# Fewer warming products, both sequences normalised first, and a direction's weights moved in whole rows on one queue

**Trace summary.** How to read it: one execution, slowest core, us unless ns; L and a number is a source line. 1 busy time by engine, 2 the same in 40 slices (tenths; PEclk the granted TensorE clock), 3 DMA queues, 4 the chain that set the end, 5 groups by cost and what they waited for, 6 DMA issues and landing times.

```text
span 139.2 us, 2576 instructions; the slowest of 8 cores (137.9 to 139.2 us)
## 1 busy us (share of the span) xinstructions
PE 131.8 (95%) x709; PEld 109.2 (78%) x709; DVE 118.0 (85%) x271; ACT 96.0 (69%) x203; POOL 95.0 (68%) x138
## 2 busy tenths in 40 slices
PE   5979999999999999699999999999999999999991
PEld 4656777888898899488888888888888888888880
DVE  2675699779768359995999999999999999999982
ACT  0449894387676987574989778977888698566540
POOL 4479164746796870079799897879878979882230
PEclk9999999999999999999999999999999999999999
DMA  3899312300743430002533223412330300000002
GB/s 80 204 257 296 108 18 105 115 0 10 185 149 113 122 109 0 0 0 68 160 113 99 40 94 113 113 23 90 115 113 13 105 0 0 0 2 5 0 5 75
DMA packets 5937, 11.19 MB, mean 80 GB/s; under 512 B 1058, under 2 KB 2850, under 8 KB 5922
## 3 DMA queue, kind: packets, MB, share of 16 engines
q1 hardware_dynamic: 5072, 9.97, 25.8%
q10 hardware_dynamic: 850, 1.05, 2.6%
HBM read 10.76 MB, written 0.26 MB: 79 GB/s over the span
## 4 chain that ended last, share of the span: by engine, by line
PE 82%; DVE 10%; POOL 3%; ACT 2%; issue 1%; DVEq 0%; POOLq 0%; ACTq 0%
PE bank L1005 12%; PE bank L1007 12%; PE bank L1006 11%; PE bank L1268 8%; PE bank L1262 8%; PE bank L1263 7%; PE bank L970 4%; PE bank L1016 4%; PE bank L1017 4%; DVE arena L784 3%; POOL arena L443 2%; PE bank L1110 2%; PE bank L1101 1%; PE bank L1046 1%; ACT L588 1%; PE bank L1031 1%
## 5 line engine op out<-in xcount | busy, mean ns | idle before, releaser
L391 POOL TENSOR_TENSOR w_lo<-w_stage,w_hi 128x384 fp32r<-128x384 f32 (+1 forms) x46 | 47.4, 1039 | 15.5 <-ACT w_hi L489 15.5
L1005 PE MATMUL bank<-x_hi,w_hi 128*128 128x512 f32 (+1 forms) x114 | 40.7, 357 | 1.7 <-DVE arena L784 1.4
L456 POOL TENSOR_TENSOR h_lo<-arena,h_hi 128x208 fp32r<-128x208 f32 (+1 forms) x45 | 30.8, 697 | 14.2 <-DVE arena L877 8.4
L1007 PE MATMUL bank<-x_lo,w_hi 128*128 128x512 f32 (+1 forms) x114 | 39.5, 346 | 0.0
L1006 PE MATMUL bank<-x_hi,w_lo 128*128 128x512 f32 (+1 forms) x114 | 39.5, 346 | 0.0
L634 ACT ACTIVATE h_hi<-arena 128x512 fp32r<-128x512 f32 x46 | 28.4, 632 | 8.7 <-DVE arena L955 6.1
L955 DVE TENSOR_TENSOR arena<-arena,bank 128x512 f32<-128x512 f32 x44 | 28.8, 675 | 0.0
L934 DVE TENSOR_TENSOR h_lo<-arena,h_hi 128x304 fp32r<-128x304 f32 (+1 forms) x44 | 28.5, 668 | 0.3 <-ACT h_hi L634 0.3
L626 ACT ACTIVATE arena<-bank 128x512 f32<-128x512 f32 x34 | 20.3, 596 | 9.9 <-PE bank L1007 9.8
L1005 PEld LDWEIGHTS bank<-x_hi,w_hi 128*128 128x128 f32 x114 | 21.5, 189 | 5.5 <-issue 2.5
L891 DVE TENSOR_TENSOR arena<-bank,arena 128x512 f32<-128x512 f32 x34 | 23.1, 681 | 1.8 <-PE bank L1007 1.7
(11 more groups left out here) (150 smaller groups left out, 164.1 us busy)
## 6 DMA issues: line engine op xcount, KB each, us to landing
w_stage<-in_wall SPq DMA_DIRECT2D x22, 384.0 KB, 3.2
arena<-in_wc SPq DMA_DIRECT2D x2, 192.0 KB, 5.4
arena<-in_wc ACTq DMA_DIRECT2D x1, 384.0 KB, 7.3
arena<-in_wc ACTq DMA_DIRECT2D x1, 256.0 KB, 6.2
w_stage<-in_wall SPq DMA_DIRECT2D x1, 224.0 KB, 5.1
arena<-in_x SPq DMA_DIRECT2D x1, 128.0 KB, 2.5
arena<-in_x ACTq DMA_DIRECT2D x1, 128.0 KB, 2.9
arena<-in_wc ACTq DMA_DIRECT2D x1, 128.0 KB, 5.6
```

The costliest lines, as they stand in the source:

```text
L391: pool.tensor_tensor(parts(w_lo[:, at], i), parts(staged(i), i), parts(w_hi[:, at].bitcast(F32), i), ALU.subtract).then_inc(wlo_ready, 1)
L456: pool.tensor_tensor(h_lo[q % NH][:, own], h[:, own], h_hi[q % NH][:, own].bitcast(F32), ALU.subtract).then_inc(lop_ready, 1)
L1005: pe.matmul(o, wk[0], hi, start=first, stop=False)
L1007: return pe.matmul(o, wk[0], lo, start=False, stop=final)
```

**Old kernel.**

| | before |
|---|---|
| median time | 141.15 us |
| the profiled execution, its own time | 140.97 us |
| span of that execution, slowest core | 139.2 us (all cores 137.9 to 139.2) |
| granted TensorE clock, each core | 1.0 (one core 0.999) |
| TensorE matmul busy | 131.8 us, 95% |
| VectorE busy | 118.0 us, 85% |
| ScalarE busy | 96.0 us, 69% |
| GpSimd busy | 95.0 us, 68% |
| chain that ended last | PE 82%, DVE 10%, POOL 3%, ACT 2%, issue 1% |
| DMA | 11.19 MB in 5937 packets |

**Computes.**

```python
# x: [16, 256, 128]
x = x + mixer(layernorm(x))
x = x + experts(layernorm(x))       # 64 routed experts of 88, top 8, and a shared one of 176

def mixer(x):
    xn = rmsnorm(x, norm_w)
    out_f = mamba2(xn[..., :64], f_weights)                 # forward direction
    out_b = flip(mamba2(flip(xn[..., 64:]), b_weights))     # backward direction
    return x + concat(out_f, out_b) @ op_w.T + op_b

def mamba2(u):
    z, xBC, dt = split(u @ in_w.T)                          # gate z, x|B|C, time step
    xBC = silu(conv_b + sum(xp[:, k:k + l, :] * conv_w[:, k] for k in range(4)))
    dt = softplus(dt + dt_bias); dA = exp(-exp(A_log) * dt)
    y = scan(dA, dt * x, B, C) + x * D
    return rmsnorm(y * silu(z)) * gnorm_w @ outp_w.T
```

**Modification.** Eight products on zeros instead of twelve come first, and 1, 1 and 1 instead of 0, 1 and 2 stand before and behind the two turnings. VectorE normalises both sequences ahead of the copy of `few_ps`. The projection, the gate's weights and the taps of a direction lie in one tile in the order they have in memory, and come in three transfers on SyncE's queue: direction 0's gate, projection and first two tap blocks (384 KB), its other four tap blocks (256 KB), all of direction 1 (640 KB). Before, they came as two projections (192 KB each) and two half-height gates (32 KB each) on SyncE's queue and three tap transfers (128, 256 and 384 KB) on ScalarE's. GpSimd makes the decay constant between its first and second fold of taps, not between the second and third, and the gate's product waits for its own direction's transfer.

```diff
-STAY_WARM = (1, 2)
-WARM = 12
+STAY_WARM = (1, 1, 1)
+WARM = 8
...
-        inw = cut(D, 3 * P)
-        z_w = cut(P)
-        tap_sb = cut(D, 6, P)
+        wc = cut(D, TAPS_AT + 6 * P)
+        inw = wc[:, :, P:TAPS_AT]
+        tap_sb = wc[:, :, TAPS_AT:TAPS_AT + 6 * P].rearrange("p d (s c) -> p d s c", s=6)
...
-            for d in range(D):
-                sp.dma_start(inw[:, d, :], wc_d[:, d, P:TAPS_AT]).then_inc(inw_in[d], 16)
-            for d in range(D):
-                sp.dma_start(z_w[halves_of[d], :], wc_d[halves_of[d], d, 0:P]).then_inc(z_in, 16)
+            first = TAPS_AT + 2 * P
+            sp.dma_start(wc[:, 0, 0:first], wc_d[:, 0, 0:first]).then_inc(wc_in[0], 16)
+            sp.dma_start(wc[:, 0, first:], wc_d[:, 0, first:]).then_inc(taps_in, 16)
+            sp.dma_start(wc[:, 1, :], wc_d[:, 1, :]).then_inc(wc_in[1], 16)
...
-            pool.wait_ge(inw_in[0], 16)
-            pool.wait_ge(tap0_in, 16)
+            pool.wait_ge(wc_in[0], 16)
             taps_of(0, 0)
-            pool.wait_ge(taps_in[0], 16)
-            taps_of(0, 1)
             pool.wait_ge(few_copied, 1)
             ...
+            pool.wait_ge(taps_in, 16)
+            taps_of(0, 1)
             taps_of(0, 2)
-            pool.wait_ge(inw_in[1], 16)
-            pool.wait_ge(taps_in[1], 16)
+            pool.wait_ge(wc_in[1], 16)
             for g in range(3):
                 taps_of(1, g)
...
-            taps(0, 0, 2).then_inc(tap0_in, 16)
-            taps(0, 2, 6).then_inc(taps_in[0], 16)
-            taps(1, 0, 6).then_inc(taps_in[1], 16)
...
             normal(0)
+            normal(1)
             dve.wait_ge(few_ready, 1)
             dve.tensor_copy(dt_col, few_ps).then_inc(few_copied, 1)
             dve.wait_ge(cols_in, 16)
             dve.wait_ge(pads_ready, 2 * S)
-            normal(1)
             reverse_stack(0, 0)
...
-                    pe.wait_ge(z_in, D * 16)
-                    pe.matmul(cz_ps[d][:, L:2 * L], z_w[part, :], stack[s][d][part, at:at + L], start=True, stop=True)
+                    pe.wait_ge(wc_in[d], 16)
+                    pe.matmul(cz_ps[d][:, L:2 * L], wc[part, d, 0:P], stack[s][d][part, at:at + L], start=True, stop=True)
...
+            keep_warm(STAY_WARM[0])
             turned(0)
-            keep_warm(STAY_WARM[0])
+            keep_warm(STAY_WARM[1])
             turned(1)
-            keep_warm(STAY_WARM[1])
+            keep_warm(STAY_WARM[2])
```

More of the change, by code:

```diff
@@ L218, in bidirectional_mamba_moe @@
             sem(n) for n in ("cols_in", "few_in", "rows_in", "mo_in", "gwt_in"))
-        inw_in, z_in = [sem(f"inw_in{d}") for d in range(D)], sem("z_in")
-        tap0_in, taps_in = sem("tap0_in"), [sem(f"taps_in{d}") for d in range(D)]
+        wc_in, taps_in = [sem(f"wc_in{d}") for d in range(D)], sem("taps_in")
         w_in = [sem(f"w_in{i}") for i in range(NSTAGE)]
@@ L470, in _ @@
             act.dma_start(few[0:1, :], rows_d[0:1, ROW_DTB:ROW_OPB]).then_inc(few_in, 16)
-            def taps(d, a, b):
-                return act.dma_start(tap_sb[:, d, a:b, :], wc_d[:, d, TAPS_AT + a * P:TAPS_AT + b * P].rearrange("p (s c) -> p s c", s=b - a))
-            taps(0, 0, 2).then_inc(tap0_in, 16)
-            taps(0, 2, 6).then_inc(taps_in[0], 16)
-            taps(1, 0, 6).then_inc(taps_in[1], 16)
             def residual(s):
```

**Forecast.** One chain was taken to bound the start: twelve products on zeros, tiny products, VectorE's copy, the second sequence's normalising and turning. Turning it about 1.5 us earlier gave a sum of 1.5 to 1.9 us: 139.5 us, range 138.2 to 141.3.

**Effect.** Change in run time: +0.2%.

The changed kernel takes 141.34 us (median of 20 runs) beside 141.12 us for the kernel before (20 runs): a ratio of 1.002, 95% interval 1.0012 to 1.0029. On a second chip it was 142.04 beside 141.80 us, 1.0024 (1.0011 to 1.0037). The change costs 0.2 to 0.3 us; a gain of 1.6 us was forecast.

The account below looks back on a forecast made before the run.

Parts of the forecast that it names:

- Normalising the second sequence no longer waits for the copy and starts at 5.9 us: Second sequence, before its turning: VectorE's copy held normalising until 7.71 us; without that hold it starts 1.8 us earlier.
- Four products fewer free TensorE 1.8 us earlier: Start of TensorE's work: four products on zeros fewer, 0.46 us each, free it at about 5.2 us.
- What can eat some of it: First turning: if TensorE speeds up with work done, the turning falls into the slow part, at about 0.4 us.
- The strongest way to the other side: First convolutions: fewer products and gaps keep TensorE at half speed until about 13 us, adding some 3 us: 142.6 us.
- the class with 0.82: Whole kernel: a time within 2% of the kernel before, given a chance of 0.82.
- The 384 KB stand first on one queue and land no later, likely a microsecond earlier: Folded taps for the first convolution: GpSimd idled 1.86 us for a transfer until 7.74 us; the 384 KB come no later.
- Behind the first convolution everything moves up alike: Behind the chain at the start: TensorE works without a pause, so the 1.5 to 1.9 us gained carries through.
- The expert stage: Expert stage of the kernel: expected to give nothing and take nothing.

**Why the prediction was wrong.**

The main cause of the measured outcome: on about half of the cores TensorE was not yet at full pace (0.43 us for a product of 512 columns and not about 0.23) when the eight products ended, and behind them, with the tiny products next, it stayed at half pace until 10 or 11 us. On the slowest core that gave back all that the change had won there. The first half of the first convolution ended at 11.50 us where it had ended at 11.41 us, and the last sum of the output started at 136.31 beside 136.26 us.

Two experiments show it. With twelve products first and all else as changed, every core had its time steps in 1.1 us again instead of up to 2.0, and the slowest core was level with the kernel before (+0.03 us, -0.18 to +0.23). With the kernel before and only its first products cut to eight, the slowest core was no faster (+0.22 us, -0.01 to +0.44). A third speaks for the place of the tiny products: with five products on zeros behind them instead of one, thirteen in all, the late cores still rose only from 10 us on, and the kernel took 143.15 us beside 141.80 us for the kernel before.

That makes the kernels level. The 0.2 to 0.3 us by which the changed one is slower stand behind the last sum: where the program closes, SyncE's queue waits 0.5 us for TensorE's sequencer and not 0.2. It does so on every core of the four profiled executions with the weights moved in whole rows, and on none of the four with the weights moved as before, whatever the first products and the order on VectorE. Which part of the new way does it stays open.

Point by point:

- *Normalising the second sequence no longer waits for the copy and starts at 5.9 us.* Right in kind: it began at 6.30 instead of 7.71 us on the slowest core, behind its factor, which GpSimd had at 6.27 us there. It is worth nothing where TensorE is the later one.
- *Four products fewer free TensorE 1.8 us earlier.* They did, by 1.7 us (5.32 beside 7.03 us); this is the saving on which the sum stood. The hold that was removed is worth 0.75 us more: with twelve products kept, the stretch from their end to the first convolution took 3.00 us on the core longest at half pace (7.03 to 10.03 us) where the kernel before took 3.75.
- *What can eat some of it: the first turning falls into the slow part, about 0.4 us.* This is the term that was mis-sized, and the step that failed: it measured about 2.5 us. The slow part did not end behind the first turning. Against the kernel with twelve products and all else as changed it took in the tiny products (+0.4 us), both turnings and the products on zeros around them (+1.0 us), the time steps (+0.8 us) and on core 2 the first half of the first convolution (+0.27 us). That is what the 1.7 and the 0.75 us had won. The profile before held a warning: all twelve products had run at half pace on six of its eight cores (5.48 to 5.49 us), so on these the rise stood at the very end of what was to be cut or behind it, and nothing showed that it would come without them.
- *The strongest way to the other side: half speed until about 13 us, 3 us lost, 142.6 us.* The mechanism was the real one. It lasted until 11 us on the slowest core, and cost 2.5 us and not 3. It was given no chance of its own: 142.6 us lies within 2% of the kernel before, in the class with 0.82, and above the stated range.
- *The 384 KB stand first on one queue and land no later, likely a microsecond earlier.* Not so. The first fold of taps, which waits for them, began at 7.34 to 8.46 us beside 7.08 to 7.88 us. "DMA: Bandwidth & Descriptors" of the Trainium skill, section "Queues, rings and completion order", says that SyncE's and ScalarE's queues are each one ring on each of the same 16 DMA engines, so one queue in place of two brings no engine more. The trace agrees as far as it goes: these starts are no earlier than on two queues. No run shows how the engines shared their time.
- *Behind the first convolution everything moves up alike.* Right up to the last sum: with twelve products first, the core that was longest at half pace began VectorE's one step in the chain at 20 to 21 us 0.76 us before core 7 of the kernel before (20.23 and 20.99 us), and the last sum of the output again 0.76 us before it (135.50 and 136.26 us). The expert stage neither gave nor took. The close of the program did: of these 0.76 us the span shows 0.4 (138.8 beside 139.2 us). The prediction had nothing for it.
- *One core for eight.* The sum was made on one core. In the changed kernel the four cores at full pace early span 137.8 to 138.9 us beside 139.2 us for the slowest before, so an estimate for all eight like them is some tenths gained. In both profiled executions of the changed kernel the slowest core is a late one.

What the new transfers cost, smaller: with twelve products first, moving the weights as before lowered the slowest core by 0.26 us (0.07 to 0.45), from 138.96 to 138.70. In the profiled executions the closing wait alone, 0.5 and 0.2 us, would account for all of it: the cores longest at half pace start their last sum at nearly the same time (135.50 and 135.47 us) and span 138.8 and 138.4 us. The folded taps hold cores that are at full pace early: in the changed kernel the second fold ends there at 9.7 to 10.7 us and holds the second convolution product, with the decay constant (0.8 us) now ahead of it and a transfer that lands no earlier. What this order on GpSimd costs by itself was not tried.

"TensorE: Matmul & The Clock Gate" of the Trainium skill, section "Part 1: The HAM clock gate (the "warmup" mystery)", says that half rate is the default state and that sustained activity releases it, and that the moment depends on a phase that does not start with the kernel, so that one kernel shows different numbers of slow products from run to run. The traces agree: the same twelve products took 4.39 to 5.49 us on different cores and executions of these kernels, and the groups of late cores change from execution to execution (cores 2, 5, 6 and 7 in one, 1, 3 and 4 in another).

**What to carry to other kernels.**

Warming products are not overhead to be trimmed by their own duration: cut them only if the trace shows full pace before the last of them, on the core and execution in which it comes latest, and where the run-up ends is uncertain, put nearly empty products behind it. On many cores read the start of every core, since the metric takes the slowest, and a saving that most cores get is worth nothing if one in each execution misses it. And when a hold is removed, ask which engine is next in line: here the normalising moved up 1.4 us and TensorE's pace and the folded taps were waiting behind it. Set the last piece of work beside the end of the span as well: here the one came 0.05 us later and the other 0.4.

**What the runs showed of the hardware.**

The granted clock does not show the half pace. This is the slowest core of the changed kernel in stretches (us, length, busy us and instructions of PE, PEld, DVE, ACT and POOL, then PEclk, DMA share, GB/s):

```profile
5.00:8.50 3.50, 3.50 (x12) 2.56 (x11) 2.40 (x11) 0.67 (x2) 1.71 (x4) 1.00 0.90 266
8.50:10.50 2.00, 2.00 (x9) 0.76 (x8) 1.79 (x5) 1.10 (x3) 1.92 (x5) 1.00 0.88 220
...
12.00:14.00 2.00, 2.00 (x11) 1.26 (x10) 0.91 (x2) 1.97 (x3) 2.00 (x4) 1.00 0.90 217
```

The clock reads 1.00 in all three, while a product of 512 columns takes 0.43 us (1.2 GHz) in the first and one of the same form 0.23 us (near 2.4 GHz) once the pace has risen. At the start of a program the pace has to be read from the durations of equal products.

And cutting the run-up can cost more than it saves. With twelve products ahead of the tiny ones every core was at full pace by 7.9 us, some of them only within the tiny products. With 0.94 us of one-column products behind the eighth, the late cores rose only between 10 and 11.5 us, with one product on zeros behind the tiny ones as with five.

The close of a program has a length of its own. On all 64 cores of the eight profiled executions the wait for TensorE's sequencer behind the last landing was one of two values, 0.2 or 0.5 us, the same on all cores of an execution, and it went with the way the weights are moved, 130 us before.
